# Gated attention output of a scan-and-experts block, formed for two row tiles at once

### Which function is being tuned?

```python
a = tanh(x @ WA.T); b = x @ WB.T            # (b, s, 16)
g = sigmoid(x @ Wg.T + bg)                  # (b, s, 256)
dx = x @ WD.T + bD                          # (b, s, 256)
h_t = a_t * h_(t-1) + b_t                   # scan along s
y = (hs @ WC.T) * g + dx * (1.0 - g)        # the part that is changed
x = x + y                                   # with x normalised where y is formed
x = x + shared_expert(ln(x)) + top2_of_16_experts(ln(x))
```

### What does the change do?

Both recurrent products of a pair of tiles are written to the two halves of the bank cb, and difference, gating and sum are each one instruction of 128 x 512 instead of two of 128 x 256. Three semaphores (c_done, diff_ready, gated_ready) and x1_ready now count pairs, and the places in TensorE's and VectorE's order move: the first pair stands where tile 0 stood (its difference now waits for dx of tile 1 too), the second where tile 3 stood.

```diff
 # TensorE
-                def recurrent(j):
-                    if known(f, 1) or j:
-                        pe.wait_ge(diff_ready, J * f + j)
-                    pe.matmul(cb[:, 0:D], state_parts[0:96, j * P:(j + 1) * P], wc_parts[0:96, :],
-                              start=True, stop=True).then_inc(c_done, 1)
+                def recurrent(g):
+                    if known(f, 1) or g:
+                        pe.wait_ge(diff_ready, 2 * f + g)
+                    for h in range(2):
+                        at = (2 * g + h) * P
+                        last = pe.matmul(cb[:, h * D:(h + 1) * D], state_parts[0:96, at:at + P], wc_parts[0:96, :],
+                                         start=True, stop=True)
+                    last.then_inc(c_done, 1)
...
                     recurrent(0)
                     gate_and_dx(2)
-                    recurrent(1)
...
                 if front:
-                    recurrent(2)
                     gate_and_dx(3)
+                    recurrent(1)
                 if back:
                     shared_gate_up(1)
...
-                if front:
-                    recurrent(3)
                 if back:
                     if front:
                         ranks_of_block()
                     shared_gate_up(2)
                     if front:
-                        pe.wait_ge(diff_ready, J * f + J)
+                        pe.wait_ge(diff_ready, 2 * f + 2)
...
                     inner_transposes(k, 0)
 # ScalarE
                 def gate_and_dx_out(j):
                     act.wait_ge(gd_done, J * f + j + 1)
                     if known(f, 1) or j >= 2:
-                        act.wait_ge(gated_ready, J * f + j - 1)
+                        act.wait_ge(gated_ready, 2 * f + j // 2)
                         act.wait_ge(xdx_ready, J * f + j - 1)
 # VectorE
+                def y_diff(g):
+                    dve.wait_ge(c_done, 2 * f + g + 1)
+                    dve.wait_ge(dx_ready, J * f + 2 * g + 2)
+                    dve.tensor_tensor(diff[:], cb[:].rearrange("q (j d) -> q j d", j=2), dx[:],
+                                      ALU.subtract).then_inc(diff_ready, 1)
+                def y_gated(g):
+                    dve.wait_ge(gate_ready, J * f + 2 * g + 2)
+                    dve.wait_ge(diff_ready, 2 * f + g + 1)
+                    dve.scalar_tensor_tensor(diff[:], gate_t[:], 1.0, diff[:], ALU.add, ALU.mult).then_inc(gated_ready, 1)
+                def y_sum(g):
+                    dve.wait_ge(gated_ready, 2 * f + g + 1)
+                    dve.wait_ge(xdx_ready, J * f + 2 * g + 2)
+                    at = J * f + 2 * g
+                    two = tokens[:, bass.ds(at, 2), :] if not isinstance(at, int) else tokens[:, at:at + 2, :]
+                    dve.scalar_tensor_tensor(two, diff[:], 0.5, xdx[:], ALU.mult, ALU.add).then_inc(x1_ready, 1)
...
                 if front:
                     y_sum(0)
-                    y_diff(1)
                     y_stats(0)
-                    y_gated(1)
+                    y_stats(1)
                     y_means(0)
-                    y_sum(1)
-                    y_stats(1)
...
-                if front:
-                    y_diff(2)
                 # chosen
-                if front:
-                    y_gated(2)
                 # chosen_any
-                if front:
-                    y_sum(2)
...
                 if back:
                     gated_inner(1)
                 if front:
-                    y_diff(3)
+                    y_diff(1)
+                    y_gated(1)
+                    y_sum(1)
                     y_stats(2)
-                    y_gated(3)
+                if back:
+                    gated_inner(2)
+                if front:
+                    y_stats(3)
                     y_means(2)
-                    y_sum(3)
-                if back:
-                    gated_inner(2)
-                if front:
-                    y_stats(3)
                 if back:
                     innerT_rest(k, 0)
 # GpSimd
                 def x_plus_dx(j):
                     wait_apart(pool, dx_ready, J * f + j + 1)
                     if known(f, 1) or j >= 2:
-                        wait_apart(pool, x1_ready, J * f + j - 1)
+                        wait_apart(pool, x1_ready, 2 * f + j // 2)
```

More of the change, by code:

```diff
@@ L735, in half @@
                     if known(f, 1):
-                        act.wait_ge(c_done, J * f)
+                        act.wait_ge(c_done, 2 * f)
                     for q in (0, 64):
@@ L755, in half @@
                     act.wait_ge(raw_w_in, 2 * W * E)
-                    act.wait_ge(c_done, J * B)
+                    act.wait_ge(c_done, 2 * B)
                     act.wait_ge(ln2_moments, J * B)
@@ L947, in half @@
                 n3 = (s + 3) // 2 if isinstance(s, int) else n + 1 + p
[L949 to L964, removed]
+                def y_diff(g):
[13 more added lines that the diff above has]
+                    dve.scalar_tensor_tensor(two, diff[:], 0.5, xdx[:], ALU.mult, ALU.add).then_inc(x1_ready, 1)
                 def y_stats(j):
-                    dve.wait_ge(x1_ready, J * f + j + 1)
+                    dve.wait_ge(x1_ready, 2 * f + j // 2 + 1)
                     if known(f, 1):
@@ L1119, in half @@
                 if front:
-                    y_diff(3)
+                    y_diff(1)
+                    y_gated(1)
+                    y_sum(1)
                     y_stats(2)
-                    y_gated(3)
-                    y_means(2)
-                    y_sum(3)
                 if back:
@@ L1128, in half @@
                     y_stats(3)
+                    y_means(2)
                 if back:
```

### Where does the old version spend its time?

How to read it: one execution, slowest core, us unless ns; L and a number is a source line. 1 busy time by engine, 2 the same in 40 slices (tenths; PEclk the granted TensorE clock), 3 DMA queues, 4 the chain that set the end, 5 groups by cost and what they waited for, 6 DMA issues and landing times.

```text
span 742.1 us, 16372 instructions
## 1 busy us (share of the span) xinstructions
PE 600.6 (81%) x3740; PEld 502.7 (68%) x3741; DVE 545.6 (74%) x1660; ACT 321.5 (43%) x733; POOL 368.1 (50%) x516
## 2 busy tenths in 40 slices
PE   3689999999999999999998479999999999950000
PEld 2467777777777777777877378888888888840000
DVE  8878899888998889988883755555555555556776
ACT  4366455655566555665535134343343343330000
POOL 3214445644465444654445836666666666670000
PEclk9899999999999999999996689999999999995555
DMA  4896101111011111111102635555555554409998
GB/s 162 254 301 200 48 31 59 57 38 46 33 57 50 43 44 36 57 50 44 48 35 94 192 86 159 164 162 161 168 166 161 165 160 149 156 31 303 380 385 290
DMA packets 82805, 96.90 MB, mean 131 GB/s; under 512 B 10142, under 2 KB 74066, under 8 KB 82774
## 3 DMA queue, kind: packets, MB, share of 16 engines
q1 hardware_dynamic: 61270, 54.32, 24.0%
q0 software_dynamic: 13056, 33.84, 12.6%
q10 hardware_dynamic: 8448, 8.39, 3.2%
HBM read 52.04 MB, written 46.57 MB: 133 GB/s over the span
## 4 chain that ended last, share of the span: by engine, by line
PE 59%; DVE 11%; issue 9%; DMA 6%; ACT 3%; POOL 3%; SPq 1%; DVEq 1%; POOLq 0%; ACTq 0%
PE gd L601 14%; PE tr L398 7%; PE gu L405 5%; DMA raw_w<-expert_results 5%; PE gd L436 5%; PE dn L405 5%; PE tr L405 5%; PE dn L618 4%; PE gu L618 4%; PE misc L527 3%; PE misc L405 2%; PE cb L398 2%; DVE tokens L1288 2%; DVE w_lo L1225 1%; SPq L383 1%
## 5 line engine op out<-in xcount | busy, mean ns | idle before, releaser
L1350 POOL DMA_INDIRECT expert_rows<-row_buf,slot x128 | 126.9, 992 | 145.4 <-DVE slot L1007 107.1
L1418 POOL DMA_INDIRECT expert_results<-raw_w,row_ids x144 | 141.7, 984 | 68.3 <-issue 41.9
L601 PE MATMUL gd<-w_hi,bx 128*128 x576 | 111.7, 296 | 3.0 <-DVE bx L1231 3.0
L436 PE MATMUL gd<-wgd,xT 128*128 128x512 f32 x384 | 102.8, 404 | 4.9 <-DVE xT L932 4.9
L601 PEld LDWEIGHTS gd<-w_hi,bx 128*128 128x128 f32 x576 | 84.7, 191 | 5.3 <-issue 3.4
L436 PEld LDWEIGHTS gd<-wgd,xT 128*128 128x128 f32 x384 | 71.2, 195 | 19.0 <-DVE xT L932 3.1
L1250 DVE TENSOR_TENSOR raw_w<-gd,raw_w 128x256 f32<-128x256 f32 x72 | 30.5, 424 | 65.4 <-ACT raw_w L822 65.4
L398 PE MATMUL tr<-ident,row_buf 128*128 128x128 f32 x416 | 65.3, 281 | 15.1 <-issue 8.2
L1231 DVE TENSOR_TENSOR bx<-tr,bx 128x512 fp32r<-128x512 f32 x72 | 49.7, 691 | 35.1 <-ACT bx L816 35.1
L816 ACT ACTIVATE bx<-tr 128x512 fp32r<-128x512 f32 x71 | 42.4, 597 | 72.6 <-PE tr L398 69.1
L398 PEld LDWEIGHTS tr<-ident,row_buf 128*128 128x128 f32 x416 | 51.1, 144 | 29.3 <-issue 21.8
(11 more groups left out here) (158 smaller groups left out, 1271.7 us busy)
## 6 DMA issues: line engine op xcount, KB each, us to landing
row_buf<-expert_rows SPq DMA_DIRECT2D x144, 130.0 KB, 2.1
raw_w<-expert_results SPq DMA_DIRECT2D x32, 512.0 KB, 11.0
tokens<-in_x SPq DMA_DIRECT2D x16, 512.0 KB, 5.1
out<-tokens ACTq DMA_DIRECT2D x16, 512.0 KB, 7.1
expert_results<-raw_w,row_ids POOLq DMA_INDIRECT x144, 2.4
expert_rows<-fill_rows SPq DMA_DIRECT2D x17, 130.0 KB, 2.5
raw_w<-in_gate_w SPq DMA_DIRECT2D x16, 128.0 KB
raw_w<-in_up_w SPq DMA_DIRECT2D x16, 128.0 KB
```

The costliest lines, as they stand in the source:

```text
L436: pe.matmul(gd[j % 2][:], xT[a][:, c, j * P:(j + 1) * P], wgd[b][:, c, :], start=(a, b, c) == (0, 0, 0), stop=False)
L601: last = pe.matmul(bgu[p][:, h * 2 * F:(h + 1) * 2 * F], bx[a][:, p, (h * KC + c) * P:(h * KC + c + 1) * P], gate_up_w[b][:, bass.ds(at[h] ...
L1350: pool.indirect_dma_start(out=rows, out_offset=bass.IndirectOffsetOnAxis(ap=slot[:, q, choice, j:j + 1], axis=0), in_=row_buf[:, q, j, :], ...
L1418: pool.indirect_dma_start(out=results, out_offset=bass.IndirectOffsetOnAxis(ap=row_ids[:, at, h:h + 1], axis=0), in_=y[:, w, h, :], in_off ...
```

### How fast was the old version?

| | before |
|---|---|
| median of 3 runs | 747.76 us (746.65 to 750.33) |
| the profiled execution, its time | 743.91 us |
| its span | 742.1 us |
| PE busy over the span | 600.6 us, 81% |
| DVE busy over the span | 545.6 us, 74% |
| PE busy in 241 to 264 us, about one half of the pipeline | 22.46 us of 23.00 |
| DVE busy there | 20.76 us |
| ACT and POOL busy there | 13.43 and 12.12 us |
| granted TensorE clock there | 1.00 |

### What was expected?

TensorE was taken to bound the kernel; delays of 0.7 and 1.0 us less savings of 0.28 and 0.3 made about 1.1 us a half, 14 us over 15 halves: 761 us, 8 times in 10 between 749 and 771.

### Did it help?

Change in run time: +8.3%.

| | before | after |
|---|---|---|
| median | 746.19 us (10 runs) | 808.58 us (10 runs, 803.51 to 811.06) |
| ratio | | 1.0829, 95% interval 1.0793 to 1.0865 |
| span of the profiled execution | 742.1 us | 804.7 us |
| PE busy / DVE busy | 600.6 / 545.6 us | 619.9 / 533.3 us |
| instruction loads on queue q14 | 20, 0.16 MB | 39, 0.32 MB |

The account below looks back on a forecast made before the run.

Parts of the forecast that it names:

- TensorE sets the pace, and a late operand counts in full: Pipeline half: TensorE busy 22.46 of 23.00 us; VectorE savings pay only where TensorE waits, delays of its next operand fully.
- h2T comes 0.7 us later: Before the router: wide difference waits for dx of tile 1, so h2T's second half and router matmuls start 0.7 us later.
- The rest of innerT comes 1.0 us later: Between last difference and rest of innerT: three wide dependent instructions replace three narrow, delaying second inner tile's transposes 1.0 us.
- Back come 0.28 us for chosen_any and 0.3 us from VectorE's relief: Per half: TensorE's chosen_any waits go, 0.28 us; VectorE, spared some 0.5 us, may bring the second stretch forward some 0.3.
- The sum is 0.7 + 1.0 - 0.28 - 0.3, about 1.1 us a half: Whole pipeline: two delays less two savings, about 1.1 us a half; over 15 halves, less something at the ends, 14 us.
- The other side: VectorE's queue sets the half, and the kernel ends near 738 us: Rival: VectorE's queue sets the half; its 0.5 and TensorE's 0.28 us return in 15 halves; faster by over 0.5%: 0.08.

### Why was the prediction right in its direction and wrong in its size?

A half is the pipeline's work of about 23 us before the change, a turn of its loop is two halves. The main cause of the 62.4 us (746.19 to 808.58 us) is that TensorE, which had been busy 22.46 of 23.00 us, now waits in nearly every half for two operands that VectorE delivers later, h2T for the router and innerT for the shared expert, and that its clock falls to 1.2 GHz behind such waits; with both operands put ahead of the wide instructions the kernel took 28.5 us less (785.13 to 756.64 us, both without the reloads told next). Of the two h2T weighs more: in the kernel with the reloads it alone gave 23.7 us, and innerT another 3.5 us. The second cause, 23.4 us, is not in the work at all: the change took 48 instructions out ahead of VectorE's loop, so that the loop begins 6 and no longer 86 instructions before a boundary of the blocks in which its instructions come, touches four blocks for three, and was loaded anew in each turn; with 32 satisfied waits put ahead of the loop, and nothing else, the changed kernel took 785.13 us, and the kernel before, where the same edit brings the reloads about, rose from 745.14 to 760.71 us. Of the remaining 11.5 us the 32 waits are 1.2 us, and by the rows most of the rest is a wait for xT (the turned tokens that gate and dx take), 0.8 us a half, that shows when the other two are gone; no run removed it.

**TensorE sets the pace, and a late operand counts in full.** That TensorE sets the pace was right: VectorE was spared 12.3 us of busy time, and the kernel lost 62.4 us. That a delay costs its own length was too little, as the steps below show.

**h2T comes 0.7 us later.** Right as a delay: the wide difference waited for dx of the second tile, and TensorE's wait in front of the router rose from 0.40 to 1.11 us. With h2T's second half put first the time fell by 23.7 us, twice the some 11 us that 0.7 us make in 15 halves, although a wait for chosen_any, 7.5 us in 9 halves, came back with it.

**The rest of innerT comes 1.0 us later.** Nearly right: 3.59 us behind the last difference for 2.22, so 1.4 us, and a wait of 1.12 us. But the prediction took the wide instructions as the whole of it, while the xT subtraction stood behind them as well: with innerT put ahead the kernel gained only 3.5 us, as TensorE then waited for xT 12.4 us, in 14 waits.

**Back come 0.28 us for chosen_any and 0.3 us from VectorE's relief.** The first came: TensorE's waits for it, 3.9 us in 14 halves, are gone from the rows. The second did not, although VectorE was spared 12.3 us in 16 blocks, more than the 0.5 us a half that were reckoned with: a half without reload and without a fall of the clock took 24.9 us (scan to scan) against 23.3 before, 1.6 us more where 1.1 were forecast, which is about 0.7 + 1.1 - 0.28 with nothing taken off. Over 15 halves that is 24 us for 14: this term was too small.

**The steps that failed.** "The sum is 0.7 + 1.0 - 0.28 - 0.3, about 1.1 us a half" took each half's matmuls at the duration that they had, and the loop's instructions as always at hand. Neither held. Behind the wait for h2T the six matmuls of one tile's gate and dx took 2.74 us, at a clock of 0.50, where at 1.00, before, they took 1.55 us:

```profile
239.04 1.55 PE L436 MATMUL gd<-wgd,xT 128*128 128x512 f32 x6
```

```profile
270.47 2.74 PE L436 MATMUL gd<-wgd,xT 128*128 128x512 f32 x6
```

In all the lower level held for 37.5 us between 60 and 380 us (47.8 us in a repeat), where before it did not come at all. And at each of the four jumps back VectorE stood 2.8 to 3.1 and 1.8 to 2.2 us for instructions, and TensorE behind it. The scans of after show it, as starts of successive halves:

```profile
236.32 1.21 DVE L1045 TENSOR_TENSOR_SCAN states<-states,misc 16x512 f32<-16x512 f32 x1 [2.27 <-ACT states L729]
261.25 1.21 DVE L1045 TENSOR_TENSOR_SCAN states<-states,misc 16x512 f32<-16x512 f32 x1 [0.96 <-ACT states L729]
294.24 1.21 DVE L1045 TENSOR_TENSOR_SCAN states<-states,misc 16x512 f32<-16x512 f32 x1 [2.31 <-ACT states L729]
319.23 1.21 DVE L1045 TENSOR_TENSOR_SCAN states<-states,misc 16x512 f32<-16x512 f32 x1 [0.99 <-ACT states L729]
```

24.9, 33.0 and 25.0 us: every second half, the one with the jump in it, is 8 us longer. With the loop moved by 32 waits it is 26.6 us, so that over 6 of the 8 us are the reload's. Alternating lengths of equal work are the sign to look for.

**The other side: VectorE's queue sets the half, and the kernel ends near 738 us.** It did not act: of a turn of 57.5 us VectorE was busy 39.57 us, and TensorE waited for single operands and not for the sum of VectorE's work.

What the experiments leave open is how exactly the 28.5 us divide between the waits' own length and the clock, as no run held the clock up with the waits in place. Rows give an estimate: when both operands were put first a turn fell from 51.5 to 48.2 us, of which TensorE's busy time with the same matmuls was 1.7 us (46.55 to 44.83, the clock 0.97 to 1.00) and its standing 1.6 us, so about half is the clock's.

### What carries over to other kernels?

Where one engine is busy 97% of the time, list the operands that it takes next and ask of a merged instruction what it now waits for and what stands behind it in its queue; the work that it spares another engine was worth nothing here, and a new gap of the full engine can cost its clock too. After an edit that adds or removes instructions ahead of a loop, look at the instruction loads within the loop and for idle time by "issue" behind its jump: here a loop of 288 instructions was reloaded in each turn because it began 6 of them ahead of a block boundary, and 32 satisfied waits ahead of it, 1.2 us, were a cheap cure. In the kernel before the same 32 did harm, so look where the loop begins first. An instruction that the build drops moves nothing, so count the built program.

### What did the runs show of the hardware?

- VectorE's instructions came in blocks of 8 KB, 128 instructions apart in the executed sequence. A loop body that lay in three blocks was not loaded again in four taken jumps; one that touched four was loaded again in each, in both kernels (288 and 320 instructions), with a stall of 2.8 to 3.1 us behind the jump and, where the next boundary came 6 instructions on, another of 1.8 to 2.2 us; where it came 54 on, there was no second stall. The Trainium skill, "Runtime: NRT & Kernel Launch", section "Instruction fetch mechanics", says that prefetch is purely sequential, in 16 KiB blocks of 256 instructions with 32 KiB in all for most engines, and that a taken branch whose target is out of the window stalls for a DMA fetch. The traces agree on the stall, and on 32 KB if three blocks and the one fetched ahead are what is kept; the block was 8 KB here.
- TensorE's clock fell to 0.50 at 269.6 us although the longest time that it had stood idle since 254 us was 0.81 us, with sixteen matmuls of 32 columns behind that wait. It did not fall in every such half: with the loop moved, two successive halves took 24.93 us at a clock of 1.00 and 26.55 us at 0.94.
- A VectorE instruction of 128x512 took 0.68 us where one of 128x256 took 0.41 and the next was issued 0.33 us after it; two narrow ones that need not wait for each other so take 0.74 us, an estimate, little more than a wide one.
